# A drain written out tile by tile, with small unused products on TensorE, in a ViT and mixture-of-experts kernel

## The diff under test

The pipeline now ends after step 17, and each engine has the rest written out by tile (LAST is 16), with the last tile's work put ahead of older tiles' work where both are there. The single count of the y and x2 transposes becomes two, and so does that of the gate and the rank. In the drain the copy of the normalised row into the second row buffer is made by ACT and no longer by POOL. Projection and rank get PSUM banks of their own there. The count for each expert is taken from `before` plus the last tile's `member` in PSUM, without the wait for the last addition, and the expert numbers are read from the constants. `keep_warm` puts n bfloat16 products of 128 by 128 by 128 on PE, into a bank that nobody reads: 39 in the drain, 16 ahead of the table, 40 after the bias products, 12 after the first expert's rows are turned.

```diff
-            for k in range(LOOP_END, NT + 6):
+            for k in range(LOOP_END, NT + 1):
                 step(k, k, stages(k))
...
+            norm2_scale(LAST - 2)
+            keep(LAST - 4)
+            scatter_rows(LAST - 4)
+            row_ids(LAST - 2)
+            keep(LAST - 3)
+            norm2_scale(LAST - 1)
+            scatter_rows(LAST - 3)
+            norm2_scale(LAST)
+            row_ids(LAST - 1)
+            keep(LAST - 2)
+            row_ids(LAST)
+            scatter_rows(LAST - 2)
+            keep(LAST - 1)
+            scatter_rows(LAST - 1)
+            scatter_rows(LAST)
+            keep(LAST)
...
+            def second_row(n):
+                act.wait_ge(sem("x2"), n + 1)
+                scattered(act, n - 4, n - 4)
+                act.activation(row[1][n % 4][:, 0:D], row[0][n % 4][:, 0:D], ACT.Copy).then_inc(sem("row_end"), 1)
...
+            def keep_warm(n, bank=7):
+
+                for _ in range(n):
+                    pe.matmul(PS[:, bank, 0:P], onesb[:, :], onesb[:, :], start=True, stop=True)
...
+            project(LAST - 1)
+            rank(LAST - 3)
+            turn_x2(LAST - 2, LAST)
+            keep_warm(3)
+            turn_y(LAST)
+            pe.wait_ge(sem("rankc"), LAST - 3)
+            gate(LAST - 2)
+            keep_warm(2)
+            project(LAST)
+            keep_warm(4)
+            turn_x2(LAST - 1, LAST + 1)
+            keep_warm(4)
+            gate(LAST - 1)
+            keep_warm(4)
+            rank(LAST - 2)
+            keep_warm(4)
+            turn_x2(LAST, LAST + 1)
+            keep_warm(4)
+            gate(LAST)
+            rank(LAST - 1)
+            keep_warm(10)
+            rank(LAST)
+
+            pe.matmul(p_count, onesb[:, :], before[:, :], start=True, stop=False)
+            pe.matmul(p_count, onesb[:, :], member[LAST % 2][:, :], start=False, stop=True)
...
+            keep_warm(16, 3)
+            pe.wait_ge(sem("sorted"), 6)
...
             pe.matmul(PS[0:BOT, 2, 0:EXPERTS], b3r[:, :], onehot[:, :], start=True, stop=True).then_inc(sem("order"), 1)
 
+            keep_warm(40, 3)
...
             turn_rows(0)
+            keep_warm(12, 3)
...
+            residual(LAST)
+            choose(LAST - 2)
+            logits_out(LAST - 1)
+            norm2(LAST)
+            choose(LAST - 1)
+            count(LAST - 2)
+            slots_of(LAST - 2)
+            logits_out(LAST)
+            count(LAST - 1)
+            choose(LAST)
+            slots_of(LAST - 1)
+            slots_of(LAST)
```

More of the change, by code:

```diff
@@ L217, in vit_moe_kernel @@
         keyc = sb("keyc", [EXPERTS, 1])
-        vals = sb("vals", [EXPERTS, 2])
+        vals = sb("vals", [EXPERTS, 1])
         above = sb("above", [EXPERTS, EXPERTS])
@@ L260, in vit_moe_kernel @@
         p_proj = PS[:, 1, 0:D]
+        p_proj_end = PS[:, 5, 0:D]
+        p_rank_end = PS[:, 6, 0:EXPERTS]
+        p_count = PS[:, 7, D:D + EXPERTS]
         c_xT = PS[0:HALF, 6, 0:256].rearrange("p (c t) -> p c t", c=2)
@@ L273, in vit_moe_kernel @@
         INIT = 15
+        LAST = NT - 1
         block = ctx.enter_context(nc.Block())
@@ L279, in scattered @@
             if not isinstance(n, int) or n >= 0:
-                for ch in range(2):
-                    eng.wait_ge(sem(f"scattered{ch}{jn % 4}"), 4 * (n - jn % 4) + 16)
+                eng.wait_ge(sem(f"scattered{jn % 4}"), 8 * (n - jn % 4) + 32)
         def pipeline(eng, step):
@@ L467, in step @@
                             out=slots, out_offset=bass.IndirectOffsetOnAxis(ap=slu[jf % 4][:, ch:ch + 1], axis=0),
-                            in_=row[ch][jf % 4][:, :], in_offset=None).then_inc(sem(f"scattered{ch}{jf % 4}"), 16)
+                            in_=row[ch][jf % 4][:, :], in_offset=None).then_inc(sem(f"scattered{jf % 4}"), 16)
                 if "A" in stages:
@@ L501, in _, with norm2_scale, row_ids @@
             pipeline(pool, step)
+            def norm2_scale(n):
+                pool.wait_ge(sem("mv2"), n + 1)
+                pool.wait_ge(sem("x2"), n - 1)
+                pool.tensor_scalar(mv2[n % 2][:, 2:3], mv2[n % 2][:, 1:2], EPS, None, ALU.add).then_inc(sem("ve2"), 1)
+                pool.wait_ge(sem("ve2"), n + 1)
+                pool.tensor_tensor(rs2[n % 2][:, :], mv2[n % 2][:, 2:3], mhalf[:, 0:1], ALU.pow).then_inc(sem("rs2"), 1)
+            def row_ids(n):
+                scattered(pool, n - 4, n - 4)
+                for ch in range(2):
+                    pool.tensor_copy(row[ch][n % 4][:, D:D + 1].bitcast(u32), cst[:, C_DEST + ch * NT + n:C_DEST + ch * NT + n + 1]).then_inc(sem("row"), 1)
@@ new lines, in scatter_rows @@
+            def scatter_rows(n):
+                pool.wait_ge(sem("slot"), n + 1)
+                pool.wait_ge(sem("x2"), n + 1)
+                if n >= LAST - 2:
+                    pool.wait_ge(sem("row"), 3 * (LAST - 2) + 2 * (n - LAST + 3))
+                    pool.wait_ge(sem("row_end"), n - LAST + 3)
+                else:
+                    pool.wait_ge(sem("row"), 3 * n + 3)
+                for ch in range(2):
+                    pool.indirect_dma_start(
+                        out=slots, out_offset=bass.IndirectOffsetOnAxis(ap=slu[n % 4][:, ch:ch + 1], axis=0),
+                        in_=row[ch][n % 4][:, :], in_offset=None).then_inc(sem(f"scattered{n % 4}"), 16)
@@ new lines, in keep @@
+            def keep(n):
+                pool.wait_ge(sem("top8"), n + 1)
+                pool.tensor_copy(logits[:, n, :], lgs[n % 4][:, :]).then_inc(sem("kept"), 1)
+                pool.tensor_copy(top2[:, n, :], top8[n % 2][:, 0:2]).then_inc(sem("kept"), 1)
+            pool.wait_ge(sem("exp"), LAST)
+            pool.wait_ge(sem("yv"), LAST - 2)
+            pool.wait_ge(sem("den"), LAST - 2)
+            pool.tensor_tensor(pvc[LAST % 2][:, :].rearrange("p (h d) -> p h d", d=HD),
+                               p_class[LAST % 2].unsqueeze(2).to_broadcast([P, HEADS, HD]),
+                               vcls[:, :].rearrange("p (h d) -> p h d", d=HD), ALU.mult).then_inc(sem("pvc"), 1)
@@ new lines, in _ @@
+            pool.tensor_tensor(psum2[LAST % 2][:, :], p_class[LAST % 2], p_sink[LAST % 2], ALU.add).then_inc(sem("psum2"), 1)
+            norm2_scale(LAST - 2)
[10 more added lines that the diff above has]
+            scatter_rows(LAST - 2)
@@ L628, in step @@
                 if "D" in stages:
-                    act.wait_ge(sem("yx_t"), k - 2)
+                    act.wait_ge(sem("y_t"), d + 1)
+                    if "E" in stages:
+                        act.wait_ge(sem("x2_t"), e + 1)
                     need(act, "proj", d - 1)
@@ L632, in step @@
                 if "E" in stages:
-                    act.wait_ge(sem("yx_t"), k - 2)
-                    need(act, "tail", e - 1)
+                    act.wait_ge(sem("x2_t"), e + 1)
+                    need(act, "gate", e - 1)
                     act.activation(x2T[je % 2][:, :, :], p_x2T, ACT.Copy).then_inc(sem("x2T"), 1)
@@ L646, in _, with y_copy, x2_copy @@
             pipeline(act, step)
+            def second_row(n):
+                act.wait_ge(sem("x2"), n + 1)
+                scattered(act, n - 4, n - 4)
+                act.activation(row[1][n % 4][:, 0:D], row[0][n % 4][:, 0:D], ACT.Copy).then_inc(sem("row_end"), 1)
+            def y_copy(n):
+                act.wait_ge(sem("y_t"), n + 1)
+                act.wait_ge(sem("proj"), n - 1)
+                act.activation(yT[n % 2][0:HALF, :, :], p_yT, ACT.Copy).then_inc(sem("yT"), 1)
+            def x2_copy(n):
+                act.wait_ge(sem("x2_t"), n + 1)
+                act.wait_ge(sem("gate"), n - 1)
+                act.activation(x2T[n % 2][:, :, :], p_x2T, ACT.Copy).then_inc(sem("x2T"), 1)
+            act.wait_ge(sem("p_t"), LAST)
+            act.activation(pT[LAST % 2][:, 0:4, :], p_pTa, ACT.Copy).then_inc(sem("pTa"), 1)
+            act.activation(pT[LAST % 2][:, 4:6, :], p_pTb, ACT.Copy).then_inc(sem("pTb"), 1)
+            y_copy(LAST - 1)
+            x2_copy(LAST - 2)
+            second_row(LAST - 2)
+            y_copy(LAST)
+            x2_copy(LAST - 1)
+            second_row(LAST - 1)
+            x2_copy(LAST)
+            second_row(LAST)
             act.wait_ge(sem("order"), 3)
@@ L855, in step @@
                             ins = pe.transpose(p_yT[:, q, :], y[jd % 2][:, q * HALF:(q + 1) * HALF], ident)
+                        ins.then_inc(sem("y_t"), 1)
                     if "E" in stages:
@@ L862, in step @@
                             ins = pe.transpose(p_x2T[:, q, :], row[0][je % 4][:, q * HALF:(q + 1) * HALF], ident)
-                    ins.then_inc(sem("yx_t"), 1)
+                        ins.then_inc(sem("x2_t"), 1)
                 if "C" in stages:
@@ L894, in step @@
                         ins = pe.matmul(p_gate, x2T[je % 2][:, q, :], gwT[:, q, :], start=(q == 0), stop=(q == 1))
+                    ins.then_inc(sem("gate"), 1)
                 if "F" in stages:
@@ L898, in step @@
```

(158 more changed lines are left out.)

## The program it belongs to

```python
h = tok(x); h = concat([cls_tok, h])                 # (32, 65, 192)
h = h + attn(layernorm(h))                           # 12 heads, causal, with sinks
xt = layernorm(h).reshape(-1, 192)
scores = softmax(xt @ gate_w.T)                      # 32 experts
topk_w, topk_idx = top_k(scores, 2)
topk_w = topk_w / (topk_w.sum(-1, keepdims=True) + 1e-20)
a = gelu(xt @ W1[e] + b1[e])                         # 192 -> 512
a = gelu(a @ W2[e] + b2[e])                          # 512 -> 512
z = a @ W3[e] + b3[e]; out_e = z @ Wl[e] + bl[e]     # 512 -> 64 -> 192
h = h + sum over the two chosen e of topk_w * out_e
```

## The kernel as it stood

| what | value |
|---|---|
| median of 3 runs | 548.63 us (548.52 to 551.9) |
| the profiled execution, its own time | 549.63 us |
| its span | 547.8 us |
| PE busy | 481.4 us (88%) |
| granted clock of TensorE, whole span | 0.945 |
| granted clock, 212 to 223 us | 1.00, PE busy 7.68 of 11 us |
| granted clock, 223 to 250 us | 0.52, PE busy 12.67 of 27 us |
| granted clock, 250 to 256 us | 0.58, PE busy 6.00 of 6 us |
| granted clock, 256 to 262 us | 1.00, PE busy 6.00 of 6 us |

### Profiler output for the unedited kernel

One profiled execution on the slowest core, in us unless ns is written; L12 is line 12 of the kernel. 1 busy time (PEld: TensorE's weight loads), 2 busy tenths in 40 slices (PEclk: granted clock), 3 DMA queues, 4 the chain that ended last, 5 costly groups with the idle time before them and its releaser, 6 DMA issues.

```text
span 547.8 us, 11172 instructions
## 1 busy us (share of the span) xinstructions
PE 481.4 (88%) x3804; PEld 414.5 (76%) x3805; DVE 219.5 (40%) x729; ACT 230.1 (42%) x551; POOL 141.7 (26%) x263
## 2 busy tenths in 40 slices
PE   1998986999999997449999999999999999999930
PEld 1987984777877776345677899989899999999930
DVE  4434632788788888441111121121222222222217
ACT  2744623666666664111232323333344444444414
POOL 0000101256766756640022212212221111111110
PEclk9999997999999999656999999999999999999975
DMA  8833793000000000149644455757689999998429
GB/s 233 264 118 109 257 382 109 2 1 32 31 24 22 29 22 24 35 134 281 182 138 151 150 153 162 237 180 232 198 250 276 269 277 266 282 263 264 141 85 281
DMA packets 66474, 89.64 MB, mean 164 GB/s; under 512 B 21750, under 2 KB 35936, under 8 KB 66422
## 3 DMA queue, kind: packets, MB, share of 16 engines
q1 hardware_dynamic: 61652, 80.23, 49.2%
q0 software_dynamic: 3792, 7.42, 4.0%
q10 hardware_dynamic: 978, 1.33, 0.9%
HBM read 70.41 MB, written 18.55 MB: 162 GB/s over the span
## 4 chain that ended last, share of the span: by engine, by line
PE 77%; DMA 9%; issue 5%; DVE 5%; POOL 2%; ACT 1%; ACTq 0%; POOLq 0%; SPq 0%; DVEq 0%
PE PS L988 27%; PE PS L978 14%; DMA slots<-pad 5%; PE PS L696 4%; PE PS L742 4%; PE PS L997 4%; PE PS L1007 3%; PE PS L870 3%; PE PS L967 2%; PE PS L730 2%; PE PS L699 2%; PE PS L886 2%; PE PS L807 2%; PE PS L840 1%; PE PS L826 1%
## 5 line engine op out<-in xcount | busy, mean ns | idle before, releaser
L988 PE MATMUL PS<-arena,W 128*128 128x128 f32 (+12 forms) x1024 | 163.6, 308 | 0.0
L988 PEld LDWEIGHTS PS<-arena,W 128*128 128x128 f32 x1024 | 140.1, 191 | 17.3 <-issue 9.6
L679 ACT ACTIVATE arena<-PS,b12s 128x128 f32<-128x128 f32 (+12 forms) x128 | 50.9, 398 | 149.2 <-PE PS L988 149.2
L522 POOL DMA_INDIRECT results<-arena x48 | 45.9, 957 | 241.9 <-DVE arena L1384 129.9
L978 PE MATMUL PS<-arena,W 96*128 96x128 f32 (+12 forms) x512 | 80.6, 311 | 1.2 <-DVE arena L1369 1.2
L978 PEld LDWEIGHTS PS<-arena,W 96*128 96x128 f32 x512 | 71.3, 194 | 7.5 <-issue 4.2
L674 ACT ACTIVATE arena<-PS,b12s 128x128 f32<-128x128 f32 (+12 forms) x128 | 50.9, 398 | 28.5 <-PE PS L978 21.1
L1375 DVE COPY arena<-PS 64x128 f32<-64x128 f32 (+12 forms) x32 | 10.6, 331 | 112.6 <-PE PS L997 112.6
L742 PE MATMUL PS<-tokwT,arena 128*128 128x192 f32 x256 | 44.3, 327 | 0.9 <-issue 0.5
L742 PEld LDWEIGHTS PS<-tokwT,arena 128*128 128x128 f32 x256 | 41.2, 190 | 1.4 <-issue 0.8
L1384 DVE COPY arena<-PS 128x192 f32<-128x192 f32 (+1 forms) x32 | 14.0, 439 | 67.0 <-PE PS L1007 67.0
(11 more groups left out here) (203 smaller groups left out, 666.3 us busy)
## 6 DMA issues: line engine op xcount, KB each, us to landing
W<-in_L_ffn_W_dram SPq DMA_DIRECT2D x32, 1024.0 KB, 7.9
W<-in_L_ffn_W_dram SPq DMA_DIRECT2D x32, 384.0 KB, 4.1
slots<-pad SPq DMA_DIRECT2D x1, 9312.0 KB, 29.9
arena<-in_x_dram SPq DMA_DIRECT2D x16, 512.0 KB, 4.3
W<-in_L_ffn_W_dram SPq DMA_DIRECT2D x32, 128.0 KB
W<-results SPq DMA_DIRECT2D x3, 768.0 KB, 6.1
arena<-slots SPq DMA_DIRECT2D x10, 194.0 KB, 2.5
arena<-slots SPq DMA_DIRECT2D x19, 97.0 KB, 4.3
```

The lines of the kernel that those rows point to most:

```text
L522: pool.indirect_dma_start(out=results, out_offset=bass.IndirectOffsetOnAxis(ap=xs[k % 4][0:rows, c, D:D + 1].bitcast(u32), axis=0), in_=yb ...
L679: act.activation(h2b[:, m, 0:W], PS[:, L2_BANKS[m], 0:W], ACT.Gelu, bias=b12s[:, 4 + m, k:k + 1]).then_inc(sem("g2"), 1)
L988: ins = pe.matmul(PS[:, L2_BANKS[m], 0:W], W2[slot][:, q, m * P:(m + 1) * P], h1b[:, q, 0:W], start=(q == 0), stop=(q == 3))
```

## A guess before measuring

The prediction took one chain through the last tile to POOL's last scatter to bound the drain, and TensorE the experts; 548.6 - 6 (drain) - 2.6 (clock) = 540.0 us, range 535.5 to 545.0 us.

## On the chip

New time over old: 0.9887, so faster.

| | before | after |
|---|---|---|
| median of 4 runs | 548.88 us | 542.68 us (541.86 to 543.4) |
| ratio of the runs | | 0.9887, 95% interval 0.9841 to 0.9932 |
| the profiled execution, its own time | 549.63 us | 542.17 us |
| its span | 547.8 us | 539.2 us |
| granted clock, whole span | 0.945 | 0.957 |

The kernel became 6.2 us faster (1.1%). The profiled pair differs by 8.6 us in span and by 7.5 us in its own time (the time outside the first and last record was 1.8 us before and 3.0 us after).

A forecast was written before the change was run, and what follows sets the result against it.

The forecast's parts named there:

- the two causes: Ahead of the experts: last tile out of lockstep with POOL's scatters, one copy moved, 6 us; clock raised by unused products, 2.6 us.
- The experts only shift: After the drain: the experts are bound by TensorE, so what is gained ahead of them should reach the end.
- The drain: Last tile to last scatter: row turned near 225 us, count near 228, POOL's scatters end near 233, not 239.1; 6 us.
- The clock: First expert's layer 1: unused products fill the gap ahead; 3.6 us if the clock is up by then, counted as 2.6.
- The way to the other side: Drain and first experts: products delay the in-order chain by 4 us, weights come late, clock stays down; 550 us.

## Review

### Why the prediction was right, and which step of it was off

The direction, the range and the two causes held: 540.0 us was forecast with 535.5 to 545.0, and 542.68 was measured. The gain has two causes of like size, and both lie ahead of the first expert's layer 2. The larger one in the traces is the rewritten drain: with all unused products taken out of the changed kernel, that layer still started 3.7 us earlier than in the kernel before, counted from ScalarE's exponential of the last tile's scores. POOL, which issues the scatters, waited for VectorE 5.8 us between that exponential and the last scatter before and 2.5 us after, and was busy for 1.0 us less (17.46 and 16.43 us), which is the length of the three copies of rows that ACT now makes; no run parts the new order from the moved copy. The other is the unused products behind the count: put alone into the kernel before, they brought the start forward by 2.4 us. Both together brought it forward by 6.5 us in the profiled runs, and the medians fell by 6.2. By the medians each alone gave 2.3 us (545.97 and 545.94 against 548.28), with intervals of about 1.8 us to either side, which don't tell the two apart.

**The agreement is in part luck.** The forecast gain was 8.6 us, and the spans of the profiled pair differ by 8.6; but 2.1 us of them lie ahead of the drain, where one comparison on VectorE happened to be slow five times before and twice after. The same 2.1 us bring the single times near the forecast ones: the last tile's row was turned at 224.37 us (forecast 225), the count stood at 227.52 (228), the last scatter's issue ended at 234.01 (233). Counted from the last tile's exponential, the turn came 12.0 us behind it and not the 10.5 that the forecast meant.

**The experts only shift.** The step was that they are bound by TensorE, so that a gain ahead of them reaches the end. It held for the change: from the first expert's layer 2 to the end the span is 291.3 us before and 291.4 after. It need not hold for every gain: with only the drain's 39 products left out, layer 2 started another 0.85 us earlier and that stretch took 295.0 us, in which PE waited 2.7 us for rows of later experts.

**The drain, forecast at 6 us.** This is the term that was most off; it measured 4.2 us from the last tile's exponential to the last scatter, and 0.3 us of that went again into the landing of the scatter and what follows up to layer 1. Two steps of it failed.

- The forecast took the scatter issued at 238.1 us for the last one. It is the first of tile 16's two copies; the second was issued at 239.36 and its issue ended at 240.33, so an end at 233 would have been a gain of 7.3 us and not of 6.
- It took the count for ready near 228 us, 13.5 us behind the exponential at 214.49, and three tiles of scatters at 2.4 us each to follow one another up to 233. The three tiles did follow one another and took 7.6 us (226.39 to 234.01), but they started 14.0 us behind the exponential, where the forecast meant some 11.3, and the count stood 15.1 us behind it. POOL works in order: the last tile's statistics were ready at 221.6 us, and POOL took them up at 223.00, when its scatter of tile 13 had been issued. VectorE then held the slot numbers of tile 14 back behind its own wait for that result, and POOL stood idle for 1.62 us. Both waits are there since older tiles' work stands ahead of the last tile's on one engine and behind it on another.

How much the second wait was worth was tested: with tile 14's slot numbers moved ahead of it on VectorE, that tile's scatter came 1.5 us earlier, the last scatter only 0.3 us, and the kernel took 542.96 us. The next wait, for tile 15's slot numbers, had taken its place, and behind it stood the last tile's own chain. So that wait does not account for the missing 1.8 us, and what each of the others is worth was not tried.

**The clock, forecast at 2.6 us of a possible 3.6.** It measured 2.65 us: layer 1, up to the start of layer 2, took 7.90 us before and 5.25 after. Not all of that is the products' doing: with all of them removed it took 7.0 us and not the 7.9 of before, so with and without them the changed kernel differs by 1.8 us there; why it was not 7.9 again is open. The possible 3.6 was too high as well: it came from the second expert's layer 1, whose products are 328 columns wide and the first's 344, and at a clock of 1.00 the first's took 4.87 us instead of 8.06, which is 3.2. The reason given, that products may fail to bridge the wait for the rows, is what the rows show. The 40 products lay right behind the bias products, ended at 237.8 us, PE idled for 2.3 us, and the granted clock went from 1.00 (2.4 GHz) in 238 to 240 us to 0.57 in 240 to 242. With the 39 products of the drain left out, the later ones ended 1.2 us ahead of the rows, the clock stayed at 1.00 and layer 1 took 4.87 us instead of 5.41, in a kernel of 542.32 us, which is no measurable gain over 542.68. The Trainium skill, in "TensorE: Matmul & The Clock Gate", section "What's actually happening", says that the low clock is the state of rest and that activity lifts it; the rise behind the 40 products agrees.

**The way to the other side** had products at 1.2 GHz delay the in-order drain by 4 us. They cost nothing there: the last scatter started 20.68 us behind the exponential with no products and 20.64 with them. Behind the count they can cost: in the old drain the 40 products ran straight into the turn of the first rows, and layer 1 started 0.8 us later. That the first experts' weights would come too late did not happen either: from the first expert's layer 2 on the changed kernel took 291.4 us, as before.

### What to carry to other kernels

When a drain is written out by tile, look for waits that come from two engines taking the tiles in different orders, the one that issues the scatters too; that putting the last tile first everywhere would be best was not tried. A wait removed on one engine is worth only what the next wait leaves, so follow the chain past it before giving it a number. Place unused products so that they end right before the work that needs the fast clock: here layer 1 took 4.87 us where 0 or 1.2 us lay between them and the turn of the first rows, and 5.4 to 5.7 where it was 2.0 to 2.3. The 68 behind the count did it all (which of their three groups matters was not tried), and 39 more in the drain, where nothing waited for TensorE, did nothing. Measure short stages from a landmark inside the kernel; here other operations ahead of the drain moved the spans by up to 3.7 us (the exponential stood at 210.76 to 214.49).

### What was not expected of the hardware

A comparison on VectorE with two inputs in SBUF, 128x64 elements, took 0.22 us or 1.7 us in the same loop. The timeline of VectorE in the kernel before, a short case and then a long one:

```profile
180.07 0.21 DVE L1203 TENSOR_TENSOR pick<-cst,idx 128x64 f32<-128x64 f32 x1
...
187.76 1.67 DVE L1203 TENSOR_TENSOR pick<-cst,idx 128x64 f32<-128x64 f32 x1
```

The timeline of POOL beside them:

```profile
180.58 1.01 POOL L474 TENSOR_TENSOR qk<-ropec,ropes 128x384 f32<-128x384 f32 x1
...
188.26 1.01 POOL L474 TENSOR_TENSOR qk<-ropec,ropes 128x384 f32<-128x384 f32 x1
```

In the long case it ends at 189.43, 0.16 us behind the end of POOL's addition (189.27), as if it had waited for it; all thirteen long ones of the six traces end 0.08 to 0.16 us behind that addition. Yet POOL's addition starts 0.50 us behind the comparison in the long case and 0.51 in the short one. In two traces the first comparison of the loop took 1.02 us, not counted here; there the addition started 0.07 us ahead of it, and the comparison again ended 0.08 us behind the addition. The Trainium skill, in "GPSIMD Engine Reference", section "1. Specifications", says that POOL's SBUF interfaces are shared with VectorE, with contention for instructions that have two SBUF inputs, and the long case agrees. Why one passes and the next doesn't wasn't tried. In six traces there were 5, 2, 0, 2, 3 and 1 of them, at some 0.85 us of the step each, which is of the size of what had to be told apart here.
